# Mixing the second 128 time columns of the first half on 64x64 tiles of TensorE

## What was changed

Block k=1 of the first half is now mixed by `mixing_by_pairs`: for each of the 8 groups, two strips of 64 columns of T times two pairs of batches, so 32 matmuls with 64 rows, 64 stationary columns and 64 moving columns in place of 8 matmuls of 128x128 with 128 moving columns. Each takes the 64x64 block of `mix_diag` that belongs to its pair. Pair `r` writes bank `6 + r`, where block k=1 wrote bank 7 alone; the views `mixed_y` and `split_y` of that piece follow, so that y_hl keeps its layout.

```diff
         def mixed_y(half, k, end):
             if (half, k) == (0, 0):
                 return banks[:, 0:NB, 0:GH * D].rearrange("p b (i d) -> p i b d", i=GH)
+            if half == 0:
+                return y_banks.rearrange("p r (s e) -> p s r e", e=PAIRED * D)[:, 0:GH]
             return y_banks[:, k:end].rearrange("p k (i b d) -> p (k i) b d", b=NB, d=D)
 
         def split_y(part, half, k, end):
+            if (half, k) == (0, 1):
+                return y_hl[:, part, half, k].rearrange("p (i r e) -> p i r e", r=NB // PAIRED, e=PAIRED * D)
             return y_hl[:, part, half, k:end].rearrange("p k (i b d) -> p (k i) b d", b=NB, d=D)
...
-            def mixing(half, first=0):
+            def mixing(half):
                 pe.wait_ge(x_in[half], 16)
-                if half > 0:
-                    pe.wait_ge(y_lo, KT * half)
-                for k in range(first, KT):
+                pe.wait_ge(y_lo, KT * half)
+                pe.wait_ge(diag_done, len(SPANS))
+                for k in range(KT):
...
+            def mixing_by_pairs(k):
+                pe.wait_ge(x_in[0], 16)
+                R = PAIRED * C
+                for g in range(GH):
+                    span = [groups.start <= g < groups.stop for groups in SPANS].index(True)
+                    if g == SPANS[span].start:
+                        pe.wait_ge(diag_done, span + 1)
+                    for strip in range(P // R):
+                        t = slice(strip * R, (strip + 1) * R)
+                        for r in range(NB // PAIRED):
+                            rows = slice(r * R, (r + 1) * R)
+                            last = nc.tensor.matmul(
+                                y_banks[t, r, g * R:(g + 1) * R], x_sb[rows, g, k * P + strip * R:k * P + (strip + 1) * R],
+                                mix_diag[rows, g, r * PAIRED:(r + 1) * PAIRED].rearrange("p b d -> p (b d)"),
+                                start=True, stop=True)
+                last.then_inc(mixed, 1)
...
             mixing_by_batch()
-            mixing(0, 1)
+            mixing_by_pairs(1)
             first_gates()
```

More of the change, by code:

```diff
@@ L40, in adaln_ffn @@
     SENT = 2
+    PAIRED = 2
     MT = 64
@@ L549, in mixing_by_batch @@
                 last.then_inc(mixed, 1)
-            def mixing(half, first=0):
+            def mixing(half):
                 pe.wait_ge(x_in[half], 16)
-                if half > 0:
-                    pe.wait_ge(y_lo, KT * half)
-                for k in range(first, KT):
+                pe.wait_ge(y_lo, KT * half)
+                pe.wait_ge(diag_done, len(SPANS))
+                for k in range(KT):
                     for i in range(GH):
                         g = half * GH + i
-                        span = [groups.start <= g < groups.stop for groups in SPANS].index(True)
-                        if k == first and g == SPANS[span].start:
-                            pe.wait_ge(diag_done, span + 1)
                         last = nc.tensor.matmul(y_banks[:, k, i * P:(i + 1) * P],
```

## What the kernel has to compute

```python
# x [32, 32, 256], itok [32], table [200, 32, 32]
w = table[itok]
y = einsum('bct,bcd->bdt', x, w)                  # per-batch 32x32 mixing of the channels
h = silu(einsum('bsh,hi->bsi', y, w_gate)) * einsum('bsh,hi->bsi', y, w_up)
h_sparse = h with the 2 largest |h| of every 4 neighbours kept
out = x + einsum('bsi,ih->bsh', h_sparse, w_down)
```

## The kernel as it stood

| what | value |
|---|---|
| time, median of 3 runs (range) | 79.05 us (78.94 to 79.2) |
| profiled execution: its own time, its span | 79.14 us, 77.8 us |
| TensorE matmul busy | 73.8 us, 95% of the span |
| VectorE / ScalarE busy | 62.2 us (80%) / 42.0 us (54%) |
| chain of waits: TensorE's share | 89% |
| granted TensorE clock | 1.00 |

### Profiler output for the unedited kernel

The page is one execution under the profiler, slowest core; times in us unless marked ns, Lnnn a source line. Parts: engine busy times, 40 slices in busy tenths (PEclk is TensorE's granted clock), DMA queues, the critical chain, the costliest instruction groups (busy, mean ns, idle before and its releaser), DMA issues.

```text
span 77.8 us, 1079 instructions
## 1 busy us (share of the span) xinstructions
PE 73.8 (95%) x394; PEld 59.3 (76%) x394; DVE 62.2 (80%) x92; ACT 42.0 (54%) x62; POOL 8.1 (10%) x17
## 2 busy tenths in 40 slices
PE   5977999999999999999999999999999999999970
PEld 2317888888888888888888888888888888888860
DVE  0007875629999999799999979999999999996370
ACT  6123763559933465699897769889380311830000
POOL 3460000000000013000713000005300000000000
DMA  0844989993580005900199990001995000002534
GB/s 1 227 144 147 298 237 304 277 426 164 173 375 0 0 0 99 168 11 0 19 196 194 198 204 2 4 0 34 202 200 103 8 0 0 0 0 78 192 135 135
DMA packets 4565, 9.64 MB, mean 124 GB/s; under 512 B 560, under 2 KB 2864, under 8 KB 4304
## 3 DMA queue, kind: packets, MB, share of 16 engines
q1 hardware_dynamic: 3488, 6.16, 23.2%
q0 software_dynamic: 928, 3.28, 22.2%
q10 hardware_dynamic: 144, 0.13, 0.5%
HBM read 5.38 MB, written 1.05 MB: 83 GB/s over the span
## 4 chain that ended last, share of the span: by engine, by line
PE 89%; DMA 5%; issue 1%; SPq 1%; DVE 1%; ACT 1%
PE banks L576 52%; PE banks L618 28%; DMA gate_raw<-in_w_gate 5%; PE banks L561 4%; PE banks L588 4%; PE banks L547 1%; DVE gate_raw L452 1%; ACT gate_hl L253 1%; SPq L192 1%; SPq L190 0%
## 5 line engine op out<-in xcount | busy, mean ns | idle before, releaser
L576 PE MATMUL banks<-y_hl,up_hl 128*128 128x512 f32 x96 | 24.2, 389 | 0.0
L618 PE MATMUL banks<-h_hl,down_hl 128*128 128x512 f32 (+1 forms) x102 | 22.0, 377 | 0.0
L576 PE MATMUL banks<-y_hl,gate_hl 128*128 128x512 f32 x84 | 21.4, 390 | 0.0
L618 PEld LDWEIGHTS banks<-h_hl,down_hl 128*128 128x128 f32 x102 | 18.5, 188 | 3.6
L576 PEld LDWEIGHTS banks<-y_hl,up_hl 128*128 128x128 f32 x96 | 18.0, 188 | 3.7
L576 PEld LDWEIGHTS banks<-y_hl,gate_hl 128*128 128x128 f32 x84 | 15.7, 188 | 3.2
L263 ACT ACTIVATE silu<-banks 128x512 f32<-128x512 f32 x16 | 9.5, 596 | 9.0 <-PE banks L576 8.7
L401 DVE TENSOR_TENSOR h<-banks,silu 128x512 f32<-128x512 f32 x12 | 8.2, 685 | 2.3 <-ACT silu L263 2.3
L284 ACT ACTIVATE h_hl<-h 128x1024 fp32r<-128x1024 f32 (+1 forms) x8 | 6.7, 842 | 3.9 <-DVE h L437 3.9
L437 DVE SCALAR_TENSOR_TENSOR h<-count,h 128x512 f32<-128x512 bf16 x12 | 7.9, 684 | 0.1
L270 ACT ACTIVATE x_sb<-h 128x512 f32<-128x512 f32 x8 | 4.9, 626 | 1.7 <-DVE h L401 1.7
(11 more groups left out here) (38 smaller groups left out, 65.4 us busy)
## 6 DMA issues: line engine op xcount, KB each, us to landing
h_hl<-h POOLq DMA_DIRECT2D x4, 512.0 KB, 5.7
x_sb<-in_x SPq DMA_DIRECT2D x2, 512.0 KB, 4.0
up_raw<-in_w_up SPq DMA_DIRECT2D x4, 256.0 KB, 4.5
down_raw<-in_w_down SPq DMA_DIRECT2D x1, 1024.0 KB, 8.8
gate_raw<-in_x_t SPq DMA_DIRECT2D x1, 1024.0 KB, 4.9
down_hl<-down_raw POOLq DMA_DIRECT2D x2, 512.0 KB, 5.2
gate_raw<-in_w_gate SPq DMA_DIRECT2D x3, 256.0 KB, 4.3
out<-gate_raw SPq DMA_DIRECT2D x3, 256.0 KB, 2.3
```

Of the source, the lines that this page charges most:

```text
L576: last = nc.tensor.matmul(dst, w_hl[w][:, s, q, k, j], y_hl[:, m, half, k], start=i == 0, stop=i == len(terms) - 1)
L618: last = nc.tensor.matmul(bank[:, begin:end], down_hl[:, s, q, j, k * P:(k + 1) * P], h_hl[:, u, m, j, begin:end], start=(q, j, m, s) == f ...
```

## Expected

The prediction took TensorE to bound the kernel almost everywhere. The first gate product's 0.15 us earlier start was to last to the end: 79.05 - 0.15 = 78.9 us, with a range of 78.7 to 79.25 us.

## On the chip

The kernel now needs 0.93% more time.

The changed kernel took 79.71 us (median of 4 runs, 79.59 to 80.09) against 79.03 us before (4 runs, 78.94 to 79.2): a ratio of 1.0093 with a 95% interval of 1.0068 to 1.0119. It is slower by 0.7 us, where 0.15 us less was forecast. The profiled execution took 79.72 us with a span of 78.4 us, 0.58 us more than the profiled one before (79.14 us).

What follows compares the result with a forecast made beforehand.

Steps and rivals of the forecast that it cites:

- the first gate product decides what the faster mixing is worth: Start of the TensorE chain: what counts is when the first gate product can start, 7.93 us before.
- The mixing on 64x64 tiles was put at 0.4 to 0.6 us instead of 0.92: Block k=1's mixing: 0.4 us at 12 ns a matmul, 0.92 us if only a strip's two row tiles overlap.
- the rival that forecast 79.95 us from tiles that run one after another: Block k=1's mixing: 32 times 58 ns, 1.85 us instead of 0.92; slower by over 0.3% had chance 0.13.
- The first gate product was to start 0.15 us sooner: First gate product: about 7.78 instead of 7.93 us, as it also needs block k=0's high part, written until 7.72 us.
- Two banks read in runs of 64 were to cost nothing: Reading block k=1's mixed banks: the same 0.60 us as four banks in runs of 32 for block k=0.
- From there TensorE has no idle time, and VectorE follows its products, so the 0.15 us should last to the end: From the first gate product to the end: the whole 0.15 us is kept, 79.05 to 78.9 us.

## Review

### Why the prediction was wrong

The main cause of the slowdown is a wait that the change brought about 50 us away from where it acts. Its 48 added TensorE instructions shift the 16 KB packets in which TensorE's instructions are fetched. The third moved from 61.5 to 57.2 us, into the accumulating transfer of the low part of h, which then took 7.0 us instead of 5.8. Its slack had been 0.7 us. It landed at 61.1 us where it was wanted at 60.6: TensorE waited 0.55 us and lost 0.14 us more in slower products behind the wait. Shown by runs: the kernel before with only 48 more instructions in its warm-up took 80.02 us; the same with the products that read that part moved behind others took 79.17 us; the changed kernel with 44 instructions more, and the packet at 50.4 us, ahead of that transfer, took 78.99 us. That it is the packet that lengthens the transfer is read from the traces: 6.9 to 7.4 us in the three kernels with the packet well inside it, 5.8 us in the four with the packet outside.

Step by step:

- That the first gate product decides what the faster mixing is worth: right. It waited for the mixing, then for the high part of block k=0.
- The mixing on 64x64 tiles was put at 0.4 to 0.6 us instead of 0.92: right. Its matmuls start between 6.88 and 7.35 us, its weight loads are busy for 0.56 us where those of the full array were for 0.97, and its matmuls for 0.69 against 1.16, modelled ends included. The tiles overlap, so the rival that forecast 79.95 us from tiles that run one after another has nothing to do with the 79.71 us measured, close as it is.
- The first gate product was to start 0.15 us sooner: right. From the first mixing matmul it took 1.53 us and not 1.70.
- Two banks read in runs of 64 were to cost nothing: right, 0.58 and 0.69 us against 0.60 and 0.69.
- "From there TensorE has no idle time, and VectorE follows its products, so the 0.15 us should last to the end": this is the step that failed, twice. First, that TensorE had no idle time before was taken to mean that nothing was near to making it wait, but the transfer of the low part of h stood 0.7 us from being a wait. Its issue row and its duration were in the trace, and landing and need could have been set side by side. Second, the extra instructions were counted as nothing, though the profile's page lists instruction packets on a queue of their own. In place of "no idle time" TensorE waited 0.55 us at 60.6 us.
- The 0.15 us itself was also lost, ahead of that. In the changed kernel the second half's mixing starts 9.98 us after the first mixing matmul, as before. It waits for the second half's block diagonal, which VectorE writes behind two products: TensorE was free at 14.58 + 6 x 0.2266 = 15.94 us, and the mixing started at 16.08. Those two products stood behind weight splits whose raw weights came late: ScalarE took up the gate weights at 11.63 us instead of 9.83. With 44 more instructions it took them up at 9.91 us, VectorE reached the diagonal sooner (15.16 us), and 0.15 of the 0.16 us lasted to the end. The first instruction packet fits this. In the changed kernel it was at 8.2 us, in the middle of the weights and 1.9 us long. In all six traces with it between 8.2 and 8.7 us ScalarE took up these weights at 11.1 to 11.8 us; with it at 9.4 us (the run that kept the gain) and at 13.8 us (before) at 9.9 and 9.8. But it was only 1.0 us long in one of the six, and no run moved it alone, so that this packet is the cause is argued, not shown.

The kernel before has this timeline row for the gate weights:

```profile
9.83 0.63 ACT L253 ACTIVATE gate_hl<-gate_raw 128x512 fp32r<-128x512 f32 x1
```

These are rows of the changed kernel's timeline:

```profile
11.63 0.63 ACT L258 ACTIVATE gate_hl<-gate_raw 128x512 fp32r<-128x512 f32 x1 [2.21 <-DMA gate_raw<-in_w_gate]
12.30 0.69 DVE L388 TENSOR_TENSOR gate_hl<-gate_raw,gate_hl 128x512 fp32r<-128x512 f32 x1 [2.15 <-ACT gate_hl L258]
...
13.62 1.28 DVE L406 TENSOR_TENSOR h<-banks,silu 128x512 f32<-128x512 f32 x2
...
14.58 1.52 PE L595 MATMUL banks<-y_hl,up_hl 128*128 128x512 f32 x6
...
15.24 0.69 DVE L382 TENSOR_TENSOR h<-h,own_block 128x512 f32<-128x512 f32 x1
```

And of the changed kernel with 44 more instructions:

```profile
9.91 0.63 ACT L258 ACTIVATE gate_hl<-gate_raw 128x512 fp32r<-128x512 f32 x1 [0.22 <-DMA gate_raw<-in_w_gate]
...
13.28 0.68 DVE L406 TENSOR_TENSOR h<-banks,silu 128x512 f32<-128x512 f32 x1
...
15.16 0.69 DVE L382 TENSOR_TENSOR h<-h,own_block 128x512 f32<-128x512 f32 x1
```

In the first, both products run back to back, held by the split ahead of them; in the second, counted from the first mixing matmul, the first product starts at 7.10 us instead of 7.52 and the diagonal at 8.98 instead of 9.14.

So the gain of the faster mixing is small whatever the packets do: with the third packet out of the way the kernel took 78.99 us against 79.05 (a ratio of 0.9987, 0.9974 to 1.0000), no more than at the limit of what can be measured, though one trace of it shows 0.15 us. The shift of the packets cost 0.7 us.

### What to carry to other kernels

Before a change is called free behind the point where it acts, list the transfers that land shortly before they are wanted, not only those that are waited for: here 0.7 us of slack on a 5.8 us transfer was the whole margin. A change that adds some tens of instructions, or reorders them, can move the instruction packets of everything behind it by several us, and one of them in the wrong transfer can cost more than the change brings; a run of the old kernel with as many added instructions that do nothing tells the two apart. Where such a transfer is close, let the products that don't need it go first: with that order the late transfer cost nothing (79.17 instead of 80.02 us, in the old kernel with 48 more instructions).

### What the runs showed of the hardware

- In the three kernels with a 16 KB instruction packet well inside it, a transfer of 512 KB took 6.9 to 7.4 us instead of 5.8. The packet takes 0.95 to 1.0 us when alone and up to 1.9 us among other traffic (at 8.2 us in the changed kernel).
- The position of the packets moves in jumps. With 24 more TensorE instructions than before the first two came 5 us sooner and the third no sooner (61.9 us); with 48 more all three moved, by 5.2, 4.7 and 4.0 us. Against the changed kernel, another order of the down products with four more waits moved the third from 57.2 to 61.4 us, and the same order without these waits to 60.15 us, while in the kernel before with 48 more instructions that order left it near 57.5 us (57.3). What sets these jumps is open.
- After the stall of 0.55 us the next products took 337, 231, 231, 235, 229, 232 and 231 ns instead of 227, at a granted clock of 1.00.
